# A decoder layer with and without products of ones in TensorE's opening

### What does this kernel compute?

```python
def reference(x, ctx, mask, ...):             # x, ctx: 64 x 64 x 128
    x = x + attn(layernorm(x))                # 16 heads of 8, rotary, softmax
    x = x + xattn(layernorm(x), ctx, ctx, mask)
    e = argmax(x_n @ centroids.T)             # x_n = layernorm(x); 8 experts
    y = x_n + relu(ln_e(x_n) @ w1[e].T + b1[e]) @ w2[e].T + b2[e]
    return x + sigmoid(x_n @ centroids[e]) * y + (1 - sigmoid(...)) * x_n
```

### Which lines change?

The 24, 8 and 16 products of ones in the opening are no longer made, and neither is the wait on `warm_ok` ahead of them. Everything else, the order of the remaining work included, stays.

```diff
-            def keep_warm(times):
-
-                for _ in range(times):
-                    nc.tensor.matmul(bankB[0][:, :], ones_b[:, :], ones_b[:, :].unsqueeze(1).broadcast_to([P, UNITS, P]), start=True, stop=True)
-
-            pe.wait_ge(warm_ok, 1)
-            keep_warm(24)
             pe.wait_ge(cst_in, 16)
             item(0, "T")
             pe.wait_ge(wqk_in, 16)
...
             for m, name in [(0, "V"), (1, "T")]:
                 item(m, name)
-            keep_warm(8)
             for m, name in projections(1, "K") + projections(1, "Q"):
                 item(m, name)
-            keep_warm(16)
             pe.wait_ge(bo_done, 1)
             scores(0, 0)
```

### What did one profiled run look like?

The page is one execution under the profiler, slowest core; times in us unless marked ns, Lnnn a source line. Parts: engine busy times, 40 slices in busy tenths (PEclk is TensorE's granted clock), DMA queues, the critical chain, the costliest instruction groups (busy, mean ns, idle before and its releaser), DMA issues.

```text
span 497.1 us, 18812 instructions
## 1 busy us (share of the span) xinstructions
PE 454.5 (91%) x7511; PEld 333.0 (67%) x7511; DVE 313.9 (63%) x1046; ACT 226.9 (46%) x529; POOL 250.8 (50%) x347
## 2 busy tenths in 40 slices
PE   8979999999899989998999899999989778898982
PEld 3457767667576746775676667676757678788882
DVE  5685668566757746683867377577756278755551
ACT  3325464365346534554563555645322543434340
POOL 3533422232933673465358336925343887844452
PEclk9979999999999999999999899999979999999997
DMA  4365244152225613521340234042127145898610
GB/s 127 105 165 133 77 149 132 56 149 86 88 78 159 173 39 102 162 63 57 98 128 25 67 98 140 24 130 98 54 73 232 50 167 167 287 320 262 230 62 5
DMA packets 65048, 59.86 MB, mean 120 GB/s; under 512 B 16109, under 2 KB 57235, under 8 KB 64962
## 3 DMA queue, kind: packets, MB, share of 16 engines
q1 hardware_dynamic: 62066, 52.15, 35.0%
q0 software_dynamic: 2896, 6.50, 3.8%
HBM read 29.83 MB, written 16.36 MB: 93 GB/s over the span
## 4 chain that ended last, share of the span: by engine, by line
PE 61%; POOL 15%; issue 11%; DVE 7%; ACT 4%; POOLq 0%; DVEq 0%; ACTq 0%
PE bank L553 12%; PE bank L491 8%; POOL out L1317 7%; PE bank L529 6%; PE bank L513 6%; PE bank L534 6%; PE bank L567 5%; PE bank L507 4%; PE bank L469 3%; PE bank L538 3%; ACT xn L687 2%; PE bank L563 2%; POOL rstd L1196 2%; PE bank L573 2%; POOL spare_pool L1315 2%
## 5 line engine op out<-in xcount | busy, mean ns | idle before, releaser
L901 DVE TENSOR_REDUCE mx<-bank 128x8 bf16<-128x512 f32 x128 | 82.3, 683 | 54.5 <-PE bank L513 54.3
L752 ACT ACTIVATE prob<-bank 128x512 f32<-128x512 f32 x128 | 75.9, 593 | 67.0 <-PE bank L534 34.4
L1222 POOL TENSOR_TENSOR prep_mem<-prep_mem 128x512 f16<-128x512 f32 x32 | 37.7, 1178 | 91.1 <-ACT prep_mem L710 52.7
L553 PEld LDWEIGHTS bank<-v,prob 128*64 128x64 f32 x2048 | 65.7, 139 | 15.5 <-issue 13.7
L553 PE MATMUL bank<-v,prob 128*64 128x18 f32 x2048 | 71.4, 213 | 0.6 <-ACT prob L752 0.6
L529 PEld LDWEIGHTS bank<-negid,mx 128*64 128x64 bf16 x2048 | 43.7, 112 | 23.4 <-issue 15.7
L529 PE MATMUL bank<-negid,mx 128*64 128x64 bf16 x2048 | 56.9, 200 | 1.2 <-DVE mx L901 1.2
L534 PE MATMUL bank<-stack_mem,kbd 96*128 96x64 f16 x1024 | 53.5, 197 | 0.0
L908 DVE RECIPROCAL rden<-bank 128x16 f32<-128x16 f32 x64 | 16.5, 258 | 57.7 <-PE bank L553 57.1
L513 PE MATMUL bank<-kbd,stack_mem 96*64 96x256 f16 x512 | 47.4, 287 | 2.1 <-DVE kbd L892 2.1
L892 DVE TENSOR_SCALAR kbd<-stack_mem,cst 96x2048 f16<-96x2048 f16 x64 | 47.8, 790 | 1.8 <-DMA stack_mem<-halves 1.7
(11 more groups left out here) (150 smaller groups left out, 774.5 us busy)
## 6 DMA issues: line engine op xcount, KB each, us to landing
stack_mem<-halves SPq DMA_DIRECT2D x96, 128.0 KB, 2.6
kbd<-wpack SPq DMA_DIRECT2D x30, 323.0 KB, 3.2
halves<-prep_mem SPq DMA_DIRECT2D x64, 128.0 KB, 2.3
xt<-sorted_in SPq DMA_DIRECT2D x39, 129.0 KB, 3.1
prep_mem<-wpack SPq DMA_DIRECT2D x9, 323.0 KB, 3.9
xin<-in_x SPq DMA_DIRECT2D x8, 256.0 KB, 3.9
cin<-in_ctx SPq DMA_DIRECT2D x8, 256.0 KB, 4.0
wpack<-in_w1t SPq DMA_DIRECT2D x8, 256.0 KB, 3.8
```

Of the source, the lines that this page charges most:

```text
L553: last = nc.tensor.matmul(bankO[b * S:(b + 1) * S, pr * 18:(pr + 1) * 18], prob[(2 * u + b) % 4][:, pr * S:(pr + 1) * S], v9[n % 2][:, 2 * ...
L752: nc.scalar.activation(prob[(2 * u + b) % 4][:, :], bankB[b][:, :], ACT.Exp, scale=SCALE).then_inc(exp_ok, 1)
L901: nc.vector.tensor_reduce(mx[u % 2][:, 8 * h:8 * h + 8], bankA[h][:, :].rearrange("p (h t) -> p h t", t=S), AX.X, ALU.max).then_inc(mx_ok, 1)
```

### How long did it take before?

| | |
|---|---|
| time, median of 3 (lowest to highest) | 506.9 us (504.9 to 509.54) |
| profiled execution, its own time | 498.98 us |
| its span | 497.1 us |
| PE (TensorE matmul) busy | 454.5 us, 91%, 7511 instructions |
| PEld (TensorE weight load) busy | 333.0 us, 67% |
| DVE busy | 313.9 us, 63% |
| ACT busy | 226.9 us, 46% |
| POOL busy | 250.8 us, 50% |

### What happened to the run time?

Slower: a run takes 0.77% more time than it did.

Without the products the kernel took 510.39 us (median of 20 runs, 504.21 to 515.34), and the kernel before, run beside it, 503.98 us (500.01 to 510.53). The ratio is 1.0077, with a 95% interval of 1.0043 to 1.0112: about 3.9 us slower, 0.8%.

What follows compares the result with a forecast made beforehand. The opening was taken as one chain across engines, with TensorE nearly always busy from about 32 us. Terms +2.0, +1.5 and +0.4 gave about 3.5 to 4 us, 0.8%, or 510.5 us, 8 in 10 between 506 and 515.

Steps and rivals of the forecast that it cites:

- The products' own time: Opening: first 24 products hold TensorE until 9.13 us, xn ready at 8.48 us, so removal wins at most 0.65 us.
- The first set of projections becomes slow: First four projections: slow stretch from 8.5 to about 14.3 us, ending near 16.4 instead of 14.35 us; +2.0 us.
- TensorE will idle some 2.5 us ahead of the second set: Before the second four projections: after the idle they may run partly at half speed, 0 to 4 us more, taken 1.5.
- The first scores add 0.4 us: First scores at the end of the opening's chain: 0.63 us at full speed, 0.4 us added without the products.
- The later fall of the clock: TensorE after the opening: the fall at 31 us happens with and without the products; no term in the sum.
- What the opening loses reaches the end: After the opening: from about 32 us TensorE is nearly always busy, so the opening's loss was taken to reach the end.

### Why was the prediction right?

The prediction was 510.5 us and 0.8% slower; measured were 510.39 us and a ratio of 1.0077. The change of 0.8% was forecast for the right reason. The agreement of the two times in us is luck: the forecast added some 3.6 us to 506.9 us, a median of 3, while the kernel before took 503.98 us beside the changed one, and the two medians lie 6.4 us apart. The forecast's reasons cover the 3.9 us that the ratio stands for, and not the 2.5 us beyond it. The main cause of the slowdown: without the products TensorE does the opening's projections partly at half speed, and these lie on the chain to the first scores, which start 3.78 us later (33.52 against 29.74 us). With the 24 products put back alone, both sets of projections took 4.0 us again and the scores started at 29.45 us; with the 8 alone only the second set did, and they started at 31.60 us. Two small terms of the sum were off in size, one was a guess that fell well, and the range left one thing out. Point by point:

- **The products' own time is worth at most 0.65 us.** The bound holds, but the forecast counted 0.5 us as won by an earlier transpose, and in the profiled execution 0.08 us was (8.89 against 8.97 us): xn was itself ready later, 8.76 us against 8.48. In other kernels without the 24 the transpose began at 8.54 to 8.59 us, so 0.4 us is the more usual. The forecast took this gain as part of the 2.0 us of the next point.
- **The first set of projections becomes slow, until about 14.3 us, and costs 2.0 us on the path.** Right in kind and nearly in size: the set took 5.96 against 4.00 us, and the second set started 2.20 us later (22.37 against 20.17 us). On the chain 1.79 us of that is the set's first four matmuls (3.76 against 1.97 us), and 0.4 us is the slower transpose ahead of them (1.09 against 0.60 us). The slow matmuls went on until about 15.3 us, 1 us longer than forecast. The reason was read from durations (14 products in 5.75 us, ten in 2.32 us), while the clock column stood at 1.00. In the changed kernel the first four matmuls took 3.76 us with the column at 1.00, and four of the same took 3.78 us at about 55 us with the column at 0.50. The Trainium skill's "TensorE: Matmul & The Clock Gate", in its Part 1 on the clock gate, says that "the default state is throttled, and activity releases the throttle"; the trace agrees, with 410 ns for each of the first 14 products and 232 ns after. The same part of that page of the Trainium skill warns that clock events in a trace can be unreliable, and this trace agrees: 1.00 in the column while a projection matmul took 1057 instead of 592 ns.
- **TensorE will idle some 2.5 us ahead of the second set, and its clock will fall: 0 to 4 us, taken as 1.5.** Idle 2.52 us, clock 0.57 from 22 to 26 us, 1.59 us lost (5.61 against 4.02). The size was a guess within a wide bound, and that it was met is luck: with the 16 products put back alone the same set lost 2.7 us (6.70 us). The reason given, that an idle time of that length is followed by a fall, does not hold by itself: with the 24 put back alone an idle time of 2.69 us cost nothing.
- **The first scores add 0.4 us.** They took 1.06 against 0.63 us, but on the chain 0.65 against 0.42 us: 0.2 us. The term was sized by the group instead of by the part the chain follows, and so was too large. With it, DVE's first maximum starts 4.0 us later (34.19 against 30.19 us); the sum of the terms was 3.9 us.
- **The later fall of the clock, from about 31 us, happens in both.** True, but the forecast took its length as fixed at what one profile showed, about 7 us. In the profiled execution of the changed kernel it lasted 27 us, in that of the kernel with the 24 and the 8 kept also 27 us, and in that of the one with the idle time around the first scores filled 14 us. It was no term of the sum and should have widened the range: single executions of either kernel are spread over 10 us and more. If the long stretch came more often without the products, that would move the medians apart by more than the opening does, as they are; 20 executions of each do not show whether it does.
- **What the opening loses reaches the end.** The measured 3.9 us and the 3.78 us at the first scores agree. Two executions with an equally long later stretch show it directly, that of the changed kernel and that of the one with the 24 and the 8 kept: the first of DVE's maxima lie 4.1 us apart (34.2 and 30.1 us) and the last, at the end of the attention, 4.0 us (394.7 and 390.7 us). In the experts' part another 2 us came on top in these two (spans 512.5 and 506.2 us); that was no part of the forecast and its cause is open.

### What carries over to other kernels?

Work of no use is not free to remove when it keeps TensorE's clock up for the first matmuls that a chain waits for: price the removal by the durations of those matmuls at either speed, times what of them lies on the chain, and not by the time of the work removed. Products placed where the engine idles anyway, ahead of a short burst on the chain, were worth having: the first 24 alone brought the first scores from 33.52 to 29.45 us, and with them in place the 8 brought nothing more (29.46 us). Products that filled the idle time ahead of long sustained work (26 before the first scores and 6 behind them) only moved the fall of the clock. A forecast time that comes out to 0.1 us says little where single executions of one kernel are spread over 10 us: hold the ratio and the start of the work on the chain against it. Before trusting the clock column at the start of a trace, compare the durations of like matmuls.

### What did the runs show of the hardware?

**A fully busy TensorE can stay at half speed.** Windows of the changed kernel, in its profiled execution:

```profile
42.00:50.00 8.00, 8.00 (x140) 6.53 (x139) 3.74 (x16) 3.78 (x9) 3.79 (x8) 0.50 0.65 131
50.00:58.00 8.00, 8.00 (x58) 5.01 (x56) 2.79 (x6) 1.20 (x2) 0.00 (x0) 0.50 0.29 97
58.00:60.00 2.00, 2.00 (x36) 1.26 (x37) 0.75 (x1) 0.32 (x1) 0.44 (x1) 0.56 0.00 0
60.00:62.00 2.00, 2.00 (x36) 1.47 (x31) 0.94 (x2) 1.57 (x4) 0.98 (x2) 1.00 0.00 0
```

PE is busy 8.00 of 8.00 us in two windows running, mostly with the matmuls of the attention, and the granted clock stays at 0.50. It rises at about 60 us (0.56 in the window to 60 us, 1.00 behind it), after a group of projections (54.76 to 58.54 us). In the kernel with the idle time around the first scores filled it rose at about 52 us, after the same kind of group (48.23 to 52.01 us); in the kernel before it rose at about 37 us (0.50 from 36 to 37 us, 0.84 from 37 to 38 us) after other matmuls. What raises it was not tested.

**The mean clock tells most of the spread between executions.** Of one and the same changed kernel, an execution with a mean clock of 0.964 had a span of 502.4 us, and one of 0.944 had 510.7 us. The other executions lie along the same line: a straight line through span and mean clock of all 21 leaves 0.8 us of scatter where the spans differ by 11 us. As an estimate, time at half speed is twice the span times what the mean clock lacks to 1: 36 and 57 us. Those 21 us more cost 8.3 us, 0.4 us for each, a little less than the half that a kernel bound by TensorE throughout would lose.

**Idle time alone doesn't predict a fall.** Ahead of the second set, 2.52, 2.59 and 2.76 us of idleness were followed by half speed in three kernels without the 24 and the 8 (sets of 5.61, 5.54 and 6.70 us), and 2.69 us with the 24 were not (4.02 us). Why is open.
